# Six PSUM banks between two uses: scores four to three, maxima two to three, exponentials by single heads

### What is the reference?

```python
def _L1_attn_ref(x, Wq, Wk, Wv, Wo):
    B, T, D = x.shape                       # 16, 512, 128
    H, hd = (N_HEADS, HEAD_DIM)             # 16, 8
    q, k, v = (proj(Wq), proj(Wk), proj(Wv))
    scores = jnp.einsum('bhqd,bhkd->bhqk', q, k) * scale
    bias = -slopes[:, None, None] * jnp.where(causal, dist, 0.0)
    scores = scores + bias[None]
    scores = jnp.where(causal[None, None], scores, -jnp.inf)
    attn = jax.nn.softmax(scores, axis=-1)
    out = jnp.einsum('bhqk,bhkd->bhqd', attn, v)
    return out.transpose(0, 2, 1, 3).reshape(B, T, D) @ Wo.T
...
x = x + _layernorm(_L0_attn_ref(_layernorm(x), ...))
x = x + _layernorm(_L0_ffn_ref(_layernorm(x), ...))     # top 2 of 8 experts
x = x + _layernorm(_L1_attn_ref(_layernorm(x), ...))
x = x + _layernorm(_L1_ffn_ref(_layernorm(x), ...))     # top 2 of 14 experts
```

### What does the change do?

`s_ps` has three banks, `m_ps` three. A score tile is now one head: it waits for the exponentials of the tile three before it and signals by itself; ScalarE's instruction covers one head and one bank. A group of maxima waits for the reduction of the group three before it. The counts that other engines wait for are scaled to match. The number and the order of TensorE's matmuls and of VectorE's reductions stay.

```diff
+HEAD_TILES = 2 * GROUPS
+SCORE_BANKS, MAX_BANKS = 3, 3
+def score_bank(turn, tile):
+    return (HEAD_TILES * turn + tile) % SCORE_BANKS
+def max_bank(turn, ph, g):
+    return (2 * MG * turn + ph * MG + g) % MAX_BANKS
...
-            if begun(GROUPS * now + g - 1):
-                pe.wait_ge(A.probs_ready, GROUPS * now + g - 1)
             for half in range(2):
-                bank = W.s_ps[:, 2 * (g % 2) + half, :]
+                tile = 2 * g + half
+                bank = W.s_ps[:, score_bank(cur, tile), :]
+                if begun(HEAD_TILES * now + tile - SCORE_BANKS + 1):
+                    pe.wait_ge(A.probs_ready, HEAD_TILES * now + tile - SCORE_BANKS + 1)
                 mm(bank[:, 0:P], W.causal[:, :], W.ident16[:, :], start=True, stop=False, ...)
-                last = mm(bank[:, 0:T - kt * P], ...)
-            last.then_inc(A.scores_full, 1)
+                mm(bank[:, 0:T - kt * P], ...).then_inc(A.scores_full, 1)
...
-                pe.wait_ge(A.probs_ready, GROUPS * at + g + 1)
+                pe.wait_ge(A.probs_ready, HEAD_TILES * at + 2 * g + 2)
...
-            if begun(count - 1):
-                pe.wait_ge(A.max_taken, count - 1)
+            if begun(count - MAX_BANKS + 1):
+                pe.wait_ge(A.max_taken, count - MAX_BANKS + 1)
-            bank = W.m_ps[:, g % 2, 0:heads * keys]...
+            bank = W.m_ps[:, max_bank(nxt, ph, g), 0:heads * keys]...
...
-            act.wait_ge(A.scores_full, GROUPS * now + g + 1)
             if begun(GROUPS * now + g - 3):
                 act.wait_ge(A.pv_done, GROUPS * now + g - 3)
-            do(A.probs[:, g % 4, :, 0:T - kt * P], W.s_ps[:, 2 * (g % 2):2 * (g % 2) + 2, 0:T - kt * P],
-               ACT.Exp, scale=SCALE).then_inc(A.probs_ready, 1)
+            for half in range(2):
+                tile = 2 * g + half
+                act.wait_ge(A.scores_full, HEAD_TILES * now + tile + 1)
+                do(A.probs[:, g % 4, half, 0:T - kt * P], W.s_ps[:, score_bank(turn, tile), 0:T - kt * P],
+                   ACT.Exp, scale=SCALE).then_inc(A.probs_ready, 1)
...
-        W.s_ps = ctx.enter_context(nc.psum_tensor("s_ps", [P, 4, T], F32))
-        W.m_ps = ctx.enter_context(nc.psum_tensor("m_ps", [P, 2, T], F32))
+        W.s_ps = ctx.enter_context(nc.psum_tensor("s_ps", [P, SCORE_BANKS, T], F32))
+        W.m_ps = ctx.enter_context(nc.psum_tensor("m_ps", [P, MAX_BANKS, T], F32))
```

More of the change, by code:

```diff
@@ L172, in scores @@
                 pe.wait_ge(A.max_loaded, 64 * now + 64)
-            if begun(GROUPS * now + g - 1):
-                pe.wait_ge(A.probs_ready, GROUPS * now + g - 1)
             for half in range(2):
-                bank = W.s_ps[:, 2 * (g % 2) + half, :]
+                tile = 2 * g + half
+                bank = W.s_ps[:, score_bank(cur, tile), :]
+                if begun(HEAD_TILES * now + tile - SCORE_BANKS + 1):
+                    pe.wait_ge(A.probs_ready, HEAD_TILES * now + tile - SCORE_BANKS + 1)
                 mm(bank[:, 0:P], W.causal[:, :], W.ident16[:, :], start=True, stop=False,
                    skip_group_check=True)
-                last = mm(bank[:, 0:T - kt * P],
-                          A.k_stack[:, cur, half, pair, kt * P:(kt + 1) * P],
-                          A.q_stack[:, cur, pair, kt * P:T], start=False, stop=True, skip_group_check=True)
-            last.then_inc(A.scores_full, 1)
+                mm(bank[:, 0:T - kt * P],
+                   A.k_stack[:, cur, half, pair, kt * P:(kt + 1) * P],
+                   A.q_stack[:, cur, pair, kt * P:T], start=False, stop=True,
+                   skip_group_check=True).then_inc(A.scores_full, 1)
         def weigh(slot, at, buf):
@@ L207, in max_group @@
             count = 2 * MG * (now + 1) + ph * MG + g
-            if begun(count - 1):
-                pe.wait_ge(A.max_taken, count - 1)
+            if begun(count - MAX_BANKS + 1):
+                pe.wait_ge(A.max_taken, count - MAX_BANKS + 1)
             keys = (qt + 1) * P
-            bank = W.m_ps[:, g % 2, 0:heads * keys].rearrange("p (h k) -> p h k", h=heads)
+            bank = W.m_ps[:, max_bank(nxt, ph, g), 0:heads * keys].rearrange("p (h k) -> p h k", h=heads)
             mm(bank[:, :, keys - P:keys], W.ident16[:, :],
@@ L493, in take_max @@
             v.tensor_reduce(A.neg_max[:, ph, qt, h0:h0 + heads],
-                            W.m_ps[:, g % 2, 0:heads * (qt + 1) * P].rearrange("p (h k) -> p h k", h=heads),
+                            W.m_ps[:, max_bank(nxt, ph, g), 0:heads * (qt + 1) * P].rearrange("p (h k) -> p h k", h=heads),
                             AX.X, ALU.max, negate=True).then_inc(A.max_taken, 1)
@@ L752, in body @@
         if isinstance(n, int) and n == B + 1:
-            sp.wait_ge(A.scores_full, GROUPS * (first + B))
+            sp.wait_ge(A.scores_full, HEAD_TILES * (first + B))
             load_weights(sp, nc, R, X, W)
@@ L783, in body @@
             if begun(GROUPS * now):
-                sp.wait_ge(A.scores_full, GROUPS * now)
+                sp.wait_ge(A.scores_full, HEAD_TILES * now)
                 sp.sem_inc(W.passed, 1)
```

### Where does the old version spend its time?

How to read it: one execution, slowest core, us unless ns; L and a number is a source line. 1 busy time by engine, 2 the same in 40 slices (tenths; PEclk the granted TensorE clock), 3 DMA queues, 4 the chain that set the end, 5 groups by cost and what they waited for, 6 DMA issues and landing times. The chain is left out here.

```text
span 2603.3 us, 62821 instructions
## 1 busy us (share of the span) xinstructions
PE 2084.4 (80%) x17788; PEld 1336.3 (51%) x17788; DVE 1755.1 (67%) x5211; ACT 1457.4 (56%) x3386; POOL 1089.6 (42%) x1245
## 2 busy tenths in 40 slices
PE   2799999898999974999916999998989999269840
PEld 1355555455555543999903555555545554157730
DVE  3677777777777732555546788888888875345558
ACT  0366666666666651777702666665656666146644
POOL 1112434343434445777721213333333332556655
PEclk9899999999999985999956999999999999579975
DMA  6233223342223222222234343334333430323345
GB/s 153 59 91 89 73 72 88 86 106 78 73 72 88 67 75 61 66 69 68 63 83 108 83 115 102 88 110 112 109 89 97 122 87 24 109 76 88 87 134 175
DMA packets 212524, 233.93 MB, mean 90 GB/s; under 512 B 30572, under 2 KB 191916, under 8 KB 204012
## 3 DMA queue, kind: packets, MB, share of 16 engines
q1 hardware_dynamic: 192236, 193.55, 28.3%
q0 software_dynamic: 17792, 36.76, 4.5%
q10 hardware_dynamic: 2240, 0.44, 0.1%
HBM read 127.98 MB, written 103.72 MB: 89 GB/s over the span
## 5 line engine op out<-in xcount | busy, mean ns | idle before, releaser
L493 DVE TENSOR_REDUCE neg_max<-m_ps 128x1 f32<-128x384 f32 (+3 forms) x1408 | 863.3, 638 | 289.2 <-PE m_ps L218 279.5
L377 ACT ACTIVATE probs<-s_ps 128x1024 f32<-128x1024 f32 (+3 forms) x1024 | 693.9, 703 | 427.4 <-PE s_ps L180 413.8
L218 PE MATMUL m_ps<-k_stack,q_stack 128*128 128x128 bf16 (+3 forms) x2048 | 517.5, 308 | 0.0
L180 PE MATMUL s_ps<-q_stack,k_stack 128*128 128x512 bf16 (+3 forms) x2048 | 507.2, 303 | 0.0
L213 PE MATMUL m_ps<-causal_sb,ident_sb 128*128 128x128 bf16 (+2 forms) x1408 | 355.0, 252 | 141.6 <-DVE neg_max L493 83.0
L178 PE MATMUL s_ps<-ident_sb,causal_sb 128*128 128x128 bf16 x2048 | 411.4, 222 | 33.7 <-ACT probs L377 19.7
L196 PE MATMUL o_ps<-probs,v_aug 128*32 128x512 f32 (+3 forms) x4096 | 382.8, 446 | 0.1
L1486 POOL DMA_INDIRECT token_out<-x_out,x_ids x278 | 297.2, 1069 | 154.6 <-issue 89.8
L1218 POOL DMA_INDIRECT sorted_in<-route_rows,route_row x256 | 256.3, 1001 | 242.4 <-DVE route_row L1063 145.0
L1420 ACT ACTIVATE x_hidden<-s_ps,x_tile 128x128 f32<-128x128 f32 x828 | 242.8, 366 | 123.0 <-PE s_ps L1387 85.6
L213 PEld LDWEIGHTS m_ps<-causal_sb,ident_sb 128*128 128x128 bf16 x1408 | 138.1, 98 | 289.5 <-DVE neg_max L493 214.2
(11 more groups left out here) (212 smaller groups left out, 2870.2 us busy)
## 6 DMA issues: line engine op xcount, KB each, us to landing
q_stack<-stack_dram SPq DMA_DIRECT2D x64, 512.0 KB
k_stack<-stack_dram SPq DMA_DIRECT2D x64, 512.0 KB
stack_dram<-part SPq DMA_DIRECT2D x64, 384.0 KB
x_rows<-sorted_in SPq DMA_DIRECT2D x278, 65.0 KB
stack_dram<-part SPq DMA_DIRECT2D x64, 256.0 KB
stack_dram<-part SPq DMA_DIRECT2D x64, 128.0 KB
route_shared<-token_out SPq DMA_DIRECT2D x16, 512.0 KB, 4.1
last_got_sb<-token_out SPq DMA_DIRECT2D x16, 512.0 KB, 4.0
```

The lines of the kernel that those rows point to most:

```text
L180: last = mm(bank[:, 0:T - kt * P], A.k_stack[:, cur, half, pair, kt * P:(kt + 1) * P], A.q_stack[:, cur, pair, kt * P:T], start=False, sto ...
L218: last = mm(bank[:, h - h0, :], A.q_stack[:, nxt, pair, qt * P:(qt + 1) * P], A.k_stack[:, nxt, half, pair, 0:keys], start=False, stop=(h ...
L377: do(A.probs[:, g % 4, :, 0:T - kt * P], W.s_ps[:, 2 * (g % 2):2 * (g % 2) + 2, 0:T - kt * P], ACT.Exp, scale=SCALE).then_inc(A.probs_read ...
L493: v.tensor_reduce(A.neg_max[:, ph, qt, h0:h0 + heads], W.m_ps[:, g % 2, 0:heads * (qt + 1) * P].rearrange("p (h k) -> p h k", h=heads), AX ...
```

### How fast was the old version?

| | before |
|---|---|
| median of three runs | 2603.86 us |
| profiled execution: its time / its span | 2605.13 us / 2603.3 us |
| TensorE busy | 2084.4 us (80%) |
| VectorE busy | 1755.1 us (67%) |
| ScalarE busy | 1457.4 us (56%) |
| GpSimd busy | 1089.6 us (42%) |
| maxima out of `m_ps` (line 493) | 1408 reductions, 863.3 us, mean 638 ns |
| exponentials (line 377) | 1024 instructions, 693.9 us, mean 703 ns |

### Did it help?

Run time went up by 1.4%.

The kernel after takes 2639.01 us, the median of four runs (2636.69 to 2645.92), against 2603.64 us for the kernel before beside it: a ratio of 1.0136, 95% interval 1.0123 to 1.0148. It is 35 us slower.

What follows compares the result with a forecast made beforehand. TensorE was taken to bound the kernel where the change acts. From 2604 us, 60 us of waits for maxima go and 25 us of waits for exponentials come: 2569, stated as 2568 us, range 2525 to 2620 us.

Steps and rivals of the forecast that it cites:

- TensorE bounds the attention layers, and only its idle time can move: Two stretches inside the attention layers: TensorE busy 815 of 915 and 764 of 860 us, its matmuls unchanged.
- The third bank for maxima takes away about 60 us of the waits for reductions: Before groups of maxima: TensorE goes on about 1.3 us longer, removing about 60 of 83.0 us of waits for VectorE.
- The split adds about 170 us of ScalarE's time, off the path: ScalarE's exponentials: splitting 1024 instructions adds 0.17 us each, about 170 us, most of it in idle time.
- The shorter lead adds about 25 us of waiting for exponentials: Before score tiles: scores run ahead three heads instead of four; TensorE's 19.7 us wait for exponentials grows by about 25 us.
- The waits come where ScalarE does sums of squares between two exponentials: Attention layers: the added wait for exponentials, about 25 us, falls where ScalarE does sums of squares between two exponentials.
- The strongest way to a slower kernel: TensorE stands at most slots for ScalarE's banks: 0.25 us at 512 slots, 128 us, about 2670 us; chance of slower 0.23.

### Why was the prediction wrong?

The prediction was 2568 us, faster by 36 us; the kernel became slower by 35 us. **The main cause: the scores now have three banks in place of four, so TensorE runs ahead of ScalarE by one head less, and that alone costs 87 us.** With single heads, four score banks and two for maxima the kernel took 2598.45 us; with three score banks and the rest alike, 2685.63 us. The third bank for maxima gives 49 us of it back, and the split into single heads changes almost nothing (-2.4 us). The sum is 87.2 - 49.4 - 2.4 = 35.4 us, the measured loss; it closes by the way the three runs are chained, so it is a split of the loss and no check of it.

- **TensorE bounds the attention layers, and only its idle time can move.** Right. Its matmuls are the same, and the differences lie in when it may start them: from the first to the last score tile, the two layers took 21 us longer each (850.4 to 871.5 us, 799.2 to 819.9).
- **The third bank for maxima takes away about 60 us of the waits for reductions.** Right, and close. In the whole change the wait fell by 68 us (83.0 to 15.1). Adding this bank alone, at three score banks, took 54 us off the wait (69.1 to 15.1) and 49 us off the time, while the wait for exponentials rose by 13. The fallen wait is a good guide to the gain, and somewhat above it. What the bank would give beside four score banks was not run. (VectorE's free time, which the prediction put at a fifth to a quarter, was 29% and 21% in the two stretches.)
- **The split adds about 170 us of ScalarE's time, off the path.** Off the path was right, the size was not: the busy time of the exponentials rose by 63 us (693.9 to 757.1). The prediction charged each further instruction 0.17 us, the part of a single instruction's duration that doesn't depend on its size. In a row they overlap, as the traces of the kernel before and then of the kernel after show for the same four heads of 512 queries (start, duration of the whole row):

```profile
662.96 1.94 ACT L377 ACTIVATE probs<-s_ps 128x1024 f32<-128x1024 f32 x2
```

```profile
728.51 2.06 ACT L391 ACTIVATE probs<-s_ps 128x512 f32<-128x512 f32 x4
```

  Two more instructions cost 0.12 us, 0.06 each, and 1024 of them 61 us. The Trainium skill, page ScalarE: Activation LUTs, section What ACT_TABLE_LOAD costs, states a fixed 186 ns for an activation whose scale and bias are immediates, and an overlap of about 93 ns between neighbours. The trace agrees: a single one of 512 elements takes 0.59 us, four in a row 2.06, so each of the three neighbours overlaps by 0.10 us.
- **The shorter lead adds about 25 us of waiting for exponentials.** This is the step that failed. The wait rose by 68 us on the matmuls and by 143 us on the weight loads (56.5 to 199.3), and the time that it cost is 87 us: more than three times the term. The mechanism was the right one, and its size was not: the prediction took the 19.7 us of before as the place to start from and gave no working for the 25. But a wait is small as long as the lead just covers the release, and says nothing on how much lead is left. The number of waits shows it: 5 on the matmuls with four banks, 152 with three, 314 with two (the last with three banks for maxima).
- **The waits come where ScalarE does sums of squares between two exponentials.** Right in the main. Of the 87.7 us of waits of the matmuls in the kernel after, 54.5 stand at the five slots (of 32, 16 in each layer) that come right behind sums of squares, 21.9 behind the table loads of the GELU, and 11.3 at all others. In time, too: between the kernels with four and with three score banks, both with single heads and two banks for maxima, those five slots take up 42.5 of 81.1 us by the traces, 0.53 us each time; the slots at the table loads take 9.9, and the 25 others 28.7, 0.07 us each time. Here is TensorE at such a place in the kernel after, where each second head stands until the exponential of the head three before it is done:

```profile
749.75 0.23 PE L190 MATMUL s_ps<-ident_sb,causal_sb 128*128 128x128 bf16 x1
749.82 0.27 PE L192 MATMUL s_ps<-q_stack,k_stack 128*128 128x256 bf16 x1
...
750.64 0.10 PEld L190 LDWEIGHTS s_ps<-ident_sb,causal_sb 128*128 128x128 bf16 x1 [0.78 <-ACT probs L391]
750.64 0.23 PE L190 MATMUL s_ps<-ident_sb,causal_sb 128*128 128x128 bf16 x1 [0.55 <-ACT probs L391]
...
751.04 0.22 PE L190 MATMUL s_ps<-ident_sb,causal_sb 128*128 128x128 bf16 x1
...
751.75 0.23 PE L190 MATMUL s_ps<-ident_sb,causal_sb 128*128 128x128 bf16 x1 [0.38 <-ACT probs L391]
...
752.23 0.85 PE L208 MATMUL o_ps<-probs,v_aug 128*32 128x384 f32 x8
```

  And the same slot, one turn earlier, with single heads, four score banks and two for maxima:

```profile
684.44 0.23 PE L190 MATMUL s_ps<-ident_sb,causal_sb 128*128 128x128 bf16 x1
...
684.61 0.22 PE L190 MATMUL s_ps<-ident_sb,causal_sb 128*128 128x128 bf16 x1
...
685.13 0.10 PEld L190 LDWEIGHTS s_ps<-ident_sb,causal_sb 128*128 128x128 bf16 x1 [0.25 <-ACT probs L391]
685.13 0.23 PE L190 MATMUL s_ps<-ident_sb,causal_sb 128*128 128x128 bf16 x1
...
685.51 0.23 PE L190 MATMUL s_ps<-ident_sb,causal_sb 128*128 128x128 bf16 x1
...
685.99 0.85 PE L208 MATMUL o_ps<-probs,v_aug 128*32 128x384 f32 x8
```

  From the first score tile to the weighing it takes 1.55 us there and 2.48 us here. But the waits of the matmuls, 87.7 us, are less than half of the 199.3 us on the weight loads, so part of the lost time is in stops of a few tenths that no row of the matmuls names: at 685.13 the weight load stood for 0.25 us and its matmul shows no wait. The longest waits also misled: the 1.5 us in each turn of the first layer behind two table loads of ScalarE seemed to be 21 us of the loss. With the GELU that needs those tables left out (the identity in its place), the kernel with three banks each and the one with four and two were 36.0 us apart, against 37.8 us with it. With four banks TensorE had stood for most of the same lateness one slot later; by the traces of the first layer, leaving the GELU out made this place 20.1 us shorter with three banks and 15.1 with four, so only 5 us of it belonged to the change.
- **The strongest way to a slower kernel**, TensorE standing at most slots until ScalarE gives a bank back, had the right sign. Priced at 0.25 us at each of 512 slots (128 us, 2670 us in all), it was nearer than the forecast; by the measured 87 us it is 0.17 us a slot in the mean. But its mechanism, a stop at most slots, is the smaller part: nearly two thirds of the loss lie at the sums of squares and the table loads, and one of the other slots loses 0.07 us. This division is read from one trace of each kernel; no run took the sums of squares out.

### What carries over to other kernels?

When a bank of PSUM is moved from one stream to another, price both sides by a measured change of the lead, and not by today's waits: a stream that hardly waits may be exactly at its lead and lose more than the other gains. Here a wait of 19.7 us stood for a bank worth 87 us. Read waits on the weight loads as well as on the matmuls, since short stops are booked as busy: of the 41.8 us that the two layers became longer, 28.6 us are in TensorE's busy time. And before a wait behind a slow stretch of another engine is put on the change's bill, look whether the old kernel sat out the same lateness at its next dependency. A bank less costs most where the engine that empties the banks does other work in between: count the lead there, and not in the mean.

### What did the runs show of the hardware that was not expected?

- Splitting an instruction of ScalarE in two costs 0.06 us when the halves follow each other without a gap (1.94 us for two of 1024 elements, 2.06 us for four of 512), and not the 0.17 us of a single instruction's duration that don't depend on its size.
- Single heads with a wait and a signal each, 1024 more of both on TensorE and on ScalarE, made no loss that shows, with the banks coming back head by head at the same time: 2598.45 us against 2600.82.
- A weight load can stand at a wait that its matmul doesn't show: 0.25 us against none, and 0.78 against 0.55.
- The price of a score bank rises as banks go: 87 us for the fourth (with two banks for maxima), 126 us for the third (with three).
